# Two-layer masked attention, 32 graphs: the value products of a step moved behind its other products

### What is the reference?

```python
h = relu(layernorm(x));  h0 = layernorm(h) * gamma + beta
q, k, v = split(h0 @ w_qkv.T)                       # 8 heads of 64
p = softmax(where(adj | eye, q @ k.T / 8, -1e9))
x = x + (p @ v) @ w_out.T + b_out
h1 = relu(layernorm(x))
q, k, v = h1 @ Wq, h1 @ Wk, h1 @ Wv                 # 4 heads of 64
p = softmax(where(adj, q @ k.T / 8, lowest))
x = x + (p @ v) @ Wo + bo
```

### What was edited?

On all three engines the order within a step changes: LATE jobs come ahead of the value products, and on ScalarE and VectorE ahead of the two copies that take the attended values. EARLY and LATE lists stay as they are; blank lines at the top of the file go away.

```diff
@@ ScalarE, one_turn
                     if has_step(turn, s):
                         exps(turn, s, 1)
+                    for j in LATE[s]:
+                        job(turn, j)
                     if has_step_before(turn, s):
                         attended_high(turn, s)
-                    for j in LATE[s]:
-                        job(turn, j)
@@ VectorE, one_turn
                     if has_step(turn, s):
                         invert(turn, s, 1)
-                    if has_step_before(turn, s):
-                        attended_low(turn, s)
                     if s == 3 and turn.has(2):
                         norm0_apply(turn)
                     for j in LATE[s]:
                         job(turn, j)
+                    if has_step_before(turn, s):
+                        attended_low(turn, s)
@@ TensorE, one_turn
                     if has_step_before(turn, s):
                         turn_probs(turn, s)
-                    for j in EARLY[s]:
+                    for j in EARLY[s] + LATE[s]:
                         job(turn, j)
                     if has_step_before(turn, s):
                         attend(turn, s)
-                    for j in LATE[s]:
-                        job(turn, j)
```

### What did one profiled run look like?

The page is one execution under the profiler, slowest core; times in us unless marked ns, Lnnn a source line. Parts: engine busy times, 40 slices in busy tenths (PEclk is TensorE's granted clock), DMA queues, the critical chain, the costliest instruction groups (busy, mean ns, idle before and its releaser), DMA issues.

```text
span 1260.1 us, 32205 instructions
## 1 busy us (share of the span) xinstructions
PE 1191.6 (95%) x9856; PEld 979.1 (78%) x9856; DVE 918.1 (73%) x3845; ACT 845.8 (67%) x2470; POOL 548.2 (44%) x650
## 2 busy tenths in 40 slices
PE   4899999999999999999999999999999999999986
PEld 3678887887878878787887878878788787888864
DVE  5788776777767788776777777777776787777663
ACT  2677766676767667676676666767676676777773
POOL 1344534444434444344444344444344443444442
PEclk9999999999999999999999999999999999999998
DMA  4001100001000100000011001010001010000000
GB/s 154 22 18 31 31 23 14 29 25 30 23 23 17 30 25 30 22 21 22 25 29 30 21 14 29 25 30 27 24 13 30 25 29 22 24 19 23 18 12 19
DMA packets 45809, 34.00 MB, mean 27 GB/s; under 512 B 19344, under 2 KB 44688, under 8 KB 45712
## 3 DMA queue, kind: packets, MB, share of 16 engines
q1 hardware_dynamic: 27728, 28.32, 7.4%
q10 hardware_dynamic: 17984, 4.72, 1.6%
HBM read 24.64 MB, written 8.39 MB: 26 GB/s over the span
## 4 chain that ended last, share of the span: by engine, by line
PE 82%; issue 6%; POOL 4%; DVE 4%; ACT 3%; DMA 0%; DVEq 0%; POOLq 0%; ACTq 0%
PE jobs L831 42%; PE attended L822 14%; PE scores_even L781 10%; PE turned_even L796 7%; PE turned_odd L796 6%; POOL probs L384 3%; PE jobs L904 2%; ACT probs L462 1%; PE scores_odd L781 1%; DVE stats L613 1%; POOL ln_scale L393 1%; DVE masked L573 1%; ACT attn_hi L481 1%; DVE weights_lo L549 0%; ACT probsT L472 0%
## 5 line engine op out<-in xcount | busy, mean ns | idle before, releaser
L384 POOL TENSOR_TENSOR probs<-probs,inverse 128x512 f32<-128x512 f32 x384 | 399.2, 1040 | 592.4 <-DVE inverse L600 592.4
L462 ACT ACTIVATE probs<-masked,shift 128x256 f32<-128x256 f32 x768 | 381.5, 500 | 101.9 <-DVE shift L583 101.8
L822 PE MATMUL attended<-probsT,values 128*64 128x256 f32 x1536 | 209.5, 394 | 6.7 <-ACT probsT L472 6.7
L472 ACT ACTIVATE probsT<-turned_even 128x512 f32<-128x512 f32 x192 | 114.2, 595 | 138.3 <-PE turned_even L796 138.2
L831 PE MATMUL jobs<-h0T_hi,weights_hi 128*128 128x256 f32 x512 | 156.0, 305 | 7.6 <-DVE weights_lo L549 6.0
L600 DVE RECIPROCAL inverse<-sums 128x2 f32<-128x2 f32 x384 | 62.6, 163 | 134.4 <-ACT probs L462 134.4
L573 DVE CUSTOM_DVE_ANT_0 masked<-scores_odd,mask 128x256 f32<-128x256 f32 x384 | 159.7, 417 | 0.0
L573 DVE CUSTOM_DVE_ANT_0 masked<-scores_even,mask 128x256 f32<-128x256 f32 x384 | 146.7, 419 | 12.3 <-issue 12.3
L822 PEld LDWEIGHTS attended<-probsT,values 128*64 128x64 f32 x1536 | 94.4, 137 | 68.7 <-issue 21.6
L796 PE MATMUL turned_even<-identity,probs 128*128 128x128 f32 x768 | 127.1, 288 | 20.1 <-POOL probs L384 20.1
L462 ACT ACTIVATION_READ_ACCUMULATOR probs<-masked,shift 128x1 f32 x768 | 145.5, 190 | 0.0
(11 more groups left out here) (85 smaller groups left out, 3424.0 us busy)
## 6 DMA issues: line engine op xcount, KB each, us to landing
x_in<-in_x SPq DMA_DIRECT2D x32, 256.0 KB, 2.8
x_again<-in_x SPq DMA_DIRECT2D x32, 256.0 KB, 2.7
out_x<-y SPq DMA_DIRECT2D x32, 256.0 KB, 2.2
adj<-in_adj ACTq DMA_DIRECT2D x64, 64.0 KB, 2.0
weights<-in_w SPq DMA_DIRECT2D x1, 1024.0 KB, 5.9
weights<-in_w SPq DMA_DIRECT2D x1, 768.0 KB, 11.1
weights<-in_w SPq DMA_DIRECT2D x1, 512.0 KB, 8.3
bias_rows<-in_bias ACTq DMA_DIRECT2D x2, 256.0 KB, 7.6
```

What stands on the lines that cost most here:

```text
L384: pool.tensor_tensor(pair, pair, inverse[:, s % 2, head, :].unsqueeze(2).to_broadcast([P, T, N]), ALU.mult).then_inc(probs_written, 1)
L462: last = act.activation(probs[:, s % 2, head, t, :], masked[:, s % 2, head, t, :], ACT.Exp, bias=shift[:, s % 2, head, t:t + 1], scale=SCA ...
L472: act.activation(probsT[:, k, head, :, :], turned[head][:, :].rearrange("p (t n) -> p t n", t=T), ACT.Copy).then_inc(probsT_written, 1)
L822: last = pe.matmul(attended[HEAD * head:HEAD * (head + 1), 0:N], v, probsT[:, k, head, t, :], start=(t == 0), stop=(t == T - 1))
```

### What were the times without the change?

| what | value |
|---|---|
| time, median of 3 runs | 1268.39 us |
| span of the profiled execution | 1260.1 us |
| TensorE matmul (PE) busy | 1191.6 us, 95% |
| VectorE (DVE) busy | 918.1 us, 73% |
| ScalarE (ACT) busy | 845.8 us, 67% |
| GpSimd (POOL) busy | 548.2 us, 44% |
| share of the chain that ended last, on PE | 82% |
| PE waits for `probs` (POOL) ahead of the transposes | 20.1 + 13.0 us |
| PE waits for `probsT` (ACT) ahead of the value products | 6.7 us |
| copy of the attended high part (L481, ACT), median | 365 ns, x192 |
| subtraction for the attended low part (L609, DVE), median | 424 ns, x192 |

### Did it help?

About level: a run takes 0.45% more time than it did.

The changed kernel takes 1272.43 us (median of 9 runs, 1271.91 to 1274.45), the kernel before, with all its runs, 1266.33 us (9 runs). The ratio is 1.0045, with a 95% interval of 1.003 to 1.0061: slower by about half a per cent.

What follows compares the result with a forecast made beforehand. TensorE, busy for 95% of the span, was taken to bound the kernel. Saved switches of 32 us less about 18 us of new wait gave some 14 to 16 us off: 1253 us, between 1237 and 1263.

Steps and rivals of the forecast that it cites:

- 32 us saved: TensorE, five of six steps: late jobs directly behind early ones save 0.20 us each over 32 turns, 32 us less.
- about 18 us of new wait: TensorE at `out0`, in each turn: waiting for the attended copies adds some 16 to 22 us, taken as about 18.
- a way to the other side: At `out0`: copies later than seen, wait about 1.2 us, 38 us lost against 32 gained, 1274 us; slower given 0.06.
- the price of a saved switch: TensorE, into and out of the value products: about 0.09 + 0.11 = 0.20 us over the steady 0.12 us pace.
- The 6.7 us of waits ahead of the value products: TensorE, ahead of the value products: 6.7 us should mostly be covered, but partly lies in the ramp at either end.
- that every turn makes this saving: TensorE, five steps with late jobs: 0.20 us saved in each, counted for all 32 turns, 32 us.
- the wait at the output job: TensorE at `out0`: attended copies queue on ScalarE behind h0T's high part, which waits for VectorE; 0.5 to 0.7 us per turn.
- the low part done at 13.7 us: Step 4's attended copies, on ScalarE and VectorE: finished at about 663.0 us on the trace, where `out0` needs them.
- TensorE at the output job at 13.0: TensorE reaching `out0`: 662.49 less one switch of 0.20, at 662.29 us on the trace.

### Why was the prediction wrong?

**Forecast: the kernel gets about 14 us faster, 1253 us (1237 to 1263). Measured: 1272.43 us against 1266.33, slower by 0.45%.** The main cause is a new wait of TensorE, once in nearly every turn, made by the new order in step 4. There ScalarE copies the high part of the attended values behind the high part of h0T, a copy that itself waits for VectorE; the output job of step 5 needs the attended low part, which VectorE makes only after that. With only these two ScalarE copies swapped, and the changed order kept otherwise, the kernel took 1250.57 us, 22 us less, and TensorE's wait for the attended low part fell from 18.8 us (30 times) to 0.9 us (once). With the new order in step 4 alone the kernel took 1291.48 us, 25 us more than before; with the new order in all steps but that one, 1250.35 us, 16 us less. So the wait costs 22 us, the new order without it gives 16, and the kernel ends up 6 us slower.

**The step that failed is the size of both terms in the sum: 32 us saved less about 18 us of new wait.** The saved switches and the new wait are where the prediction put them, but both sizes were off, and to the same side. With the wait taken away by the swap the new order saves 16 us where 32 were forecast; the wait costs 22 us, at the top of the 16 to 22 that were given for it. Of the error of some 20 us, 16 lie in the saving, which was taken once for each of five steps in all 32 turns, and 4 in the wait. The prediction also named a way to the other side, a wait of 1.2 us in each turn and 1274 us. That this comes within 2 us of the measured time is luck: it is 38 us lost against 32 gained, where the runs show 22 against 16.

**Right: the price of a saved switch.** The prediction put 0.20 us on going into the value products and out again between jobs. Late products now follow early ones at 0.12 us, and in the steps without the new wait the distance between value products fell by about 0.2 us, for instance from 5.97 to 5.77 us. With ScalarE's copies swapped, a turn in the middle of the loop that does not end a pass takes 35.72 us against 36.67 before, 0.95 us less where five switches make 1.00. The 6.7 us of waits ahead of the value products, which it hoped would mostly be covered, went to 4.7.

**Wrong: that every turn makes this saving.** The loop's turns go two to a pass, and at the end of a pass TensorE waits. Between the profiled executions of the kernel before and of the one with the swap (spans of 1260.1 and 1245.9 us), the twelve turns in the loop that do not end a pass got 11.1 us shorter in all, and the twelve that do only 1.1. Of these, the ones that stay at the higher clock got some 0.7 us shorter (39.2 to 38.5 us), while TensorE's waits ahead of the scores, for VectorE's `maxima`, grew from 5.8 to 8.3 us in all (13 times); and a stretch at the lower clock came in 10 turns instead of 5, at some 1.4 us each. The ramp up to the second turn's first value products took 2.9 us longer. The 0.95 us would be some 29 us over 31 turns; in time it is 16. The granted clock of the timed executions points the same way: it was 0.981 to 0.987 for the kernel before, and with the swap 0.978 to 0.980 in the two shorter executions (1246.26 and 1247.63 us) and 0.972 to 0.975 in the two longer ones (1253.51 and 1254.07 us). That waits, clock and ramp account for all that is missing is worked out from the traces and was not tried by itself. The kernel with the whole change shows the same: its turns that end a pass take 7.1 us more in all than before (spans of 1270.7 and 1260.1 us, while the medians are only 6.1 us apart), some 3 of it for two more stretches at the lower clock; by the eleventh of the 192 groups of value products it is 3.7 us behind, with a granted clock of 0.52 from 43 to 50 us where the kernel before has 1.00.

**Right in place, too small: the wait at the output job.** The prediction named the wait and its mechanism and gave it 0.5 to 0.7 us in each turn. The profile's own count looks like that, 18.8 us or 0.63 in each of 30 turns, but it starts at the end of the product before, and without a wait the next product starts ahead of that end. By distances between starts, the swap shows the wait at 0.91 us (6.89 against 5.98 us from the value products of step 4 to those of step 5), and the swapped kernel still loses 0.12 us ahead of the odd head's transposes there (0.61 us behind the even head's, where 0.49 is usual). Where the size went wrong, counted from the start of the transposes of step 3, with which the chain that sets the low part leaves TensorE (649.28 us before, 618.64 after):

- The forecast had the low part done at 13.7 us. The changed kernel had it done at 13.7 too (632.37), so the copies were forecast right.
- The forecast had TensorE at the output job at 13.0: the 13.2 us of before less one saved switch, that of step 4. But two saved switches lie behind the transposes of step 3, so TensorE would have been there after about 12.8. With the swap it was there after 13.0 (median), with the 0.12 us just named in it. TensorE's own time was forecast too long.
- TensorE's first product came 0.14 us after the end of the low part (632.37 to 632.51), which the sum had at nothing. Together that makes 13.9 less 12.8, some 1.1 us by which TensorE was held up.
- The wait was put at 0.5 to 0.7 us where the sum's own numbers (663.0 for the low part less 662.29 for TensorE) gave 0.7.

**Missed: the wait takes back savings made ahead of it.** The chain that ended last runs for 13.2 us of the turn over ScalarE and VectorE, from the transposes of step 3 to the output job. While it sets the time, each 0.2 us that TensorE saves in that stage only lengthens its wait, so gain and wait could not be summed as if each were fixed. In a turn that does not end a pass the four other steps alone gave 0.93 us (36.67 to 35.74), step 4 alone cost 0.48 (36.67 to 37.15), and both together gave 0.06 (to 36.61) rather than 0.45: the 0.39 us lost are about two switches. TensorE's share of the chain that ended last fell from 82% to 52% with the change, and went back to 81% with the swap.

### What carries over to other kernels?

When work is moved back in one engine's order, look in every queue that moves along at what now stands ahead of the consumer's input. A short copy that feeds the bounding engine should not stand behind one that waits for a third engine: here the order of two copies on an engine that is 67% busy was worth 22 us. And do not subtract a new wait from a gain as if both were fixed: where a chain on other engines ends the wait, the gain made ahead of it is lost in it. Nor does a gain read from one turn hold for turns of another kind: here the twelve that end a pass, with waits and more stretches at the lower clock, gave 1.1 us where the twelve others gave 11.1.

### What did the runs show of the hardware?

A switch in and out of the value products costs TensorE some 0.20 us at the higher clock (0.21 us ahead of them and 0.23 behind the first product after them, against 0.12), and the first product behind transposes of the same tile size takes 0.20 us to the next, while two dense jobs with different operands and PSUM banks follow each other at the steady 0.12 us. TensorE's clock fell to the lower level after waits of 1.30 and 0.71 us with little work between them, in 5 to 11 of 12 passes depending on the kernel, though the wait at the end of a pass is there in each.
